# One-hot matrices of a graph kernel made as products of digit factors instead of comparisons

### Which function is being tuned?

```python
# layer 2, over all edges e with src[e], dst[e]
k_e = k[src] + attr @ We
v_e = v[src] + attr @ We
alpha = einsum("ehd,ehd->eh", q[dst], k_e) / sqrt(16)      # 8 heads of 16
attn = softmax of alpha over the edges of each dst
out = segment_sum(attn[:, :, None] * v_e, dst)
# layer 4
x_src, x_dst = x[src] @ W_src + b_src, x[dst] @ W_dst + b_dst
x_edge = concatenate([x[src], x[dst]]) @ W_edge + b_edge
gates = softmax(concatenate([x_src, x_dst, x_edge]) @ W_gate + b_gate)   # 3 gates
out = segment_sum(gates[:, 0:1]*x_src + gates[:, 1:2]*x_dst + gates[:, 2:3]*x_edge, dst)
```

### What was edited?

A place in 0..127 is written as two digits of base 16. The squared distance of an edge's place to a node's number, (a - b)^2 for the high digit plus the same for the low one, is a product of six factor rows for the edges (a^2, a and 1 for each digit) with six for the nodes (1, -2b and b^2). TensorE forms it in bf16 from 6 partitions, in either orientation by swapping the operands, and ScalarE evacuates relu(1 - distance), which is 1 where both digits agree and 0 elsewhere. Four rows of edge factors are written to memory in the setup, and SyncE loads those of a part (4 rows of 512 numbers) ahead of each use: once a part in the gate stage, twice in the attention stage. VectorE's comparison goes in both stages, the four transposes of the one-hot go, and so do the four distances that ScalarE made for the attention sums; in the gate stage ScalarE evacuates two results instead of one. In the attention stage both orientations pass through PSUM bank 1, one after the other. The tail of 40 attention parts after the loop makes its one-hots as before.

```diff
+DIGIT = 16
+FACTORS, EDGE_GIVEN = 6, 4
+EDGE_FACTORS = (64, 96)
+FACTOR_W = PARTS * U * P
...
+        factor_rows = step_rows[:].bitcast(BF16)
+
+        def edge_factors(k, r):
+
+            at = EDGE_FACTORS[k]
+            return factor_rows[at:at + FACTORS, r * U * P:(r + 1) * U * P]
+        node_rows_bf = sb("node_factors", [P, P], BF16)
+
+        def node_factors(k):
+            at = EDGE_FACTORS[k]
+            return node_rows_bf[at:at + FACTORS, :]
...
-        def step_hot(free=lambda i, r: None):
-
-            def step(i, r):
-                free(i, r)
-                nc.vector.tensor_tensor(hot[:, r * U:(r + 1) * U, :], iota[:].unsqueeze(1).broadcast_to((P, U, P)),
-                                        rel_col[:, ds((i * PARTS + r) * U, U)].unsqueeze(2).broadcast_to((P, U, P)),
-                                        ALU.is_equal).then_inc(sem("hot_ready"), 1)
-            return step
...
             def hot_made(self, pe, i, r):

-                pe.wait_ge(sem("hot_ready"), self.hot0 + i * PARTS + r + 1)
+                pe.wait_ge(sem("gate_copied"), 2 * (i * PARTS + r) + 2)
...
+            sp.dma_start(edge_factors(0, r)[0:EDGE_GIVEN, :], d_factor[:, ds(n * (U * P), U * P)]).then_inc(attr_in[r], 16)
...
+            sp.dma_start(edge_factors(1, r)[0:EDGE_GIVEN, :], d_factor[:, ds(m * (U * P), U * P)]).then_inc(value_in[r], 16)
...
-        def hot_act(act, m, r, nth):
-
-            for u in range(U):
-                last = nc.scalar.activation(hot_sum[:, r * U + u, :], iota[:], ACT.Abs, bias=rel_col[:, ds(m * U + u, 1)], scale=-1.0)
-            last.then_inc(sem("hot_distance"), 1)
-            act.wait_ge(sem("hot_distance"), nth)
+        def hot_act(act, m, r):
+
+            wait(act, sem("win_done"), (m - PARTS + 1) * U)
             act.sem_inc(sem("turn"), 1)
-            rows_r = hot_sum[:, r * U:(r + 1) * U, :]
-            nc.scalar.activation(rows_r, rows_r, ACT.Relu, bias=1.0, scale=-1.0).then_inc(sem("hot_by_act"), 1)
+            act.wait_ge(sem("hot_turned"), m + 1)
+            nc.scalar.activation(hot_sum[:, r * U:(r + 1) * U, :], banks(1), ACT.Relu, bias=1.0, scale=-1.0).then_inc(sem("hot_by_act"), 1)
...
-                act.wait_ge(sem("att_turned"), n + 1)
+                act.wait_ge(sem("att_turned"), 2 * n + 1)
                 wait(act, sem("eq_done"), n - RING2 + 1)
                 nc.scalar.activation(attr_t[:, r % RING2], banks(0), ACT.Copy).then_inc(sem("att_copied"), 1)
-                nc.scalar.activation(hot_t[:, r % RING2], banks(1), ACT.Copy).then_inc(sem("att_copied"), 1)
+                act.wait_ge(sem("att_turned"), 2 * n + 2)
+                nc.scalar.activation(hot_t[:, r % RING2], banks(1), ACT.Relu, bias=1.0, scale=-1.0).then_inc(sem("att_copied"), 1)
...
-            def turn(n, whole, r):
-                pe.wait_ge(attr_in[r], 16 * U * (whole + 1))
-                pe.wait_ge(sem("hot_ready"), ATT_HOT0 + n + 1)
+            def turn(n, whole, r, hot_before):
+                pe.wait_ge(attr_in[r], 16 * (U + 1) * (whole + 1))
+                wait(pe, sem("att_copied"), 2 * n - 1)
+                for u in range(U):
+                    last = nc.tensor.transpose(banks(0)[:, u * D:(u + 1) * D], attr[:, r * U + u, :], ident[:])
+                last.then_inc(sem("att_turned"), 1)
                 wait(pe, sem("att_copied"), 2 * n)
+                if summed_in_loop(k, hot_before):
+                    pe.wait_ge(sem("hot_by_act"), hot_before + 1)
+                pe.sem_inc(sem("turn"), 1)
+                nc.tensor.matmul(banks(1), node_factors(0), edge_factors(0, r), start=True, stop=True).then_inc(sem("att_turned"), 1)
+
+            def hot_again(m, whole, r):
+
+                pe.wait_ge(value_in[r], 32 * (whole + 1))
+                pe.sem_inc(sem("turn"), 1)
+                pe.wait_ge(sem("att_copied"), 2 * (m + HOT_BACK + 1))
+                pe.sem_inc(sem("turn"), 1)
                 for u in range(U):
-                    nc.tensor.transpose(banks(0)[:, u * D:(u + 1) * D], attr[:, r * U + u, :], ident[:])
-                for u in range(U):
-                    last = nc.tensor.transpose(banks(1)[:, u * P:(u + 1) * P], hot[:, r * U + u, :], ident[:])
-                last.then_inc(sem("att_turned"), 1)
...
+                last.then_inc(sem("hot_turned"), 1)
...
-            def make_hot(n, r):
-                nc.vector.tensor_tensor(hot[:, r * U:(r + 1) * U, :], iota[:].unsqueeze(1).broadcast_to((P, U, P)),
-                                        rel_col[:, ds(n * U, U)].unsqueeze(2).broadcast_to((P, U, P)),
-                                        ALU.is_equal).then_inc(sem("hot_ready"), 1)
...
+        def gate_sp(sp):
+            def load(i, r):
+                n = i * PARTS + r
+                wait(sp, sem("gate_turned"), n - PARTS + 1)
+                sp.dma_start(edge_factors(0, r)[0:EDGE_GIVEN, :], d_factor[:, ds(n * (U * P), U * P)]).then_inc(attr_in[r], 16)
+            edge_loop(sp, [(0, load)])
...
-                nc.scalar.activation(hot_t[:, r % RING2], banks(0), ACT.Copy).then_inc(sem("gate_copied"), 1)
+                nc.scalar.activation(hot_t[:, r % RING2], banks(0), ACT.Relu, bias=1.0, scale=-1.0).then_inc(sem("gate_copied"), 1)
+                if not isinstance(i, int) or i:
+                    act.wait_ge(sem("win_done"), gate_sums.done0 + U * ((i - 1) * PARTS + r + 1))
+                nc.scalar.activation(hot[:, r * U:(r + 1) * U, :], banks(1), ACT.Relu, bias=1.0, scale=-1.0).then_inc(sem("gate_copied"), 1)
...
-                pe.wait_ge(sem("hot_ready"), GATE_HOT0 + n + 1)
-                wait(pe, sem("gate_copied"), n)
+                pe.wait_ge(attr_in[r], 16 * (U + 1) * TURNS + 16 * (i + 1))
+                wait(pe, sem("gate_copied"), 2 * n)
+                nc.tensor.matmul(banks(0), node_factors(0), edge_factors(0, r), start=True, stop=True)
                 for u in range(U):
-                    last = nc.tensor.transpose(banks(0)[:, u * P:(u + 1) * P], hot[:, r * U + u, :], ident[:])
+                    last = nc.tensor.matmul(banks(1)[:, u * P:(u + 1) * P], edge_factors(0, r)[:, u * P:(u + 1) * P], node_factors(0),
+                                            start=True, stop=True)
                 last.then_inc(sem("gate_turned"), 1)
...
-            edge_loop(dve, [(2, logits), (3, message), (2, gates), (0, step_hot(hot_free)), (4, gate_sums.step_add(dve))])
+            edge_loop(dve, [(2, logits), (3, message), (2, gates), (4, gate_sums.step_add(dve))])
...
+            sp.wait_ge(sem("factors_made"), 1)
+            for k in range(EDGE_GIVEN):
+                sp.dma_start(d_factor[k, :].rearrange("(c p e) -> p c e", p=P, e=P), edge_factor[k]).then_inc(sem("factors_out"), 16)
+            sp.wait_ge(sem("factors_made"), 2)
+            for at in EDGE_FACTORS:
+                sp.dma_start(node_rows_bf[at:at + FACTORS, :], node_factor[0:1, :, :]).then_inc(sem("factors_out"), 16)
...
+            chain.after(nc.vector.tensor_scalar(edge_f[LAST], edge_f[REL], -1.0, float(P), ALU.max, ALU.min))
+            chain.after(nc.vector.tensor_copy(edge_digit_i[0], edge_f[LAST]))
+            chain.after(nc.vector.tensor_scalar(edge_digit_i[1], edge_digit_i[0], DIGIT.bit_length() - 1, None, ALU.arith_shift_right))
+            chain.after(nc.vector.tensor_copy(edge_digit[0], edge_digit_i[1]))
+            chain.after(nc.vector.scalar_tensor_tensor(edge_digit[1], edge_digit[0], -float(DIGIT), edge_f[LAST], ALU.mult, ALU.add))
+            for k in range(2):
+                nc.vector.tensor_tensor(edge_factor[2 * k], edge_digit[k], edge_digit[k], ALU.mult)
+                last = nc.vector.tensor_copy(edge_factor[2 * k + 1], edge_digit[k])
+            last.then_inc(sem("factors_made"), 1)
...
+            nc.vector.memset(factor_rows[EDGE_FACTORS[0]:P, :], 1.0)
+            chain.after(nc.vector.tensor_copy(node_digit_i, iota[:]))
+            chain.after(nc.vector.tensor_scalar(node_digit_i, node_digit_i, DIGIT.bit_length() - 1, None, ALU.arith_shift_right))
+            chain.after(nc.vector.tensor_copy(node_digit[:, 0, :], node_digit_i))
+            chain.after(nc.vector.scalar_tensor_tensor(node_digit[:, 1, :], node_digit[:, 0, :], -float(DIGIT), iota[:], ALU.mult, ALU.add))
+            for k in range(2):
+                nc.vector.memset(node_factor[:, 2 * k, :], 1.0)
+                nc.vector.tensor_scalar(node_factor[:, 2 * k + 1, :], node_digit[:, k, :], -2.0, None, ALU.mult)
+                last = nc.vector.tensor_tensor(node_factor[:, EDGE_GIVEN + k, :], node_digit[:, k, :], node_digit[:, k, :], ALU.mult)
+            last.then_inc(sem("factors_made"), 1)
...
+            dve.wait_ge(sem("factors_out"), 16 * (EDGE_GIVEN + len(EDGE_FACTORS)))
```

More of the change, by code:

```diff
@@ L176, in program @@
         d_reset = scratch("d_reset", (STEP_PAD, P))
+        d_factor = scratch("d_factor", (EDGE_GIVEN, STEP_PAD * P), BF16)
         d_value = scratch("d_value", (P, STEPS, D))
@@ L201, in program @@
```

(48 more changed lines are left out.)

17 lines of the change are left out of this document (7 added, 10 removed).

### What did one profiled run look like?

One profiled execution on the slowest core, in us unless ns is written; L12 is line 12 of the kernel. 1 busy time (PEld: TensorE's weight loads), 2 busy tenths in 40 slices (PEclk: granted clock), 3 DMA queues, 4 the chain that ended last, 5 costly groups with the idle time before them and its releaser, 6 DMA issues.

```text
span 6762.1 us, 92124 instructions
## 1 busy us (share of the span) xinstructions
PE 4012.9 (59%) x23907; PEld 3189.0 (47%) x23908; DVE 3107.9 (46%) x9503; ACT 1333.6 (20%) x3578; POOL 2631.2 (39%) x2604
## 2 busy tenths in 40 slices
PE   0000000079999855666666665699999666666664
PEld 0000000046566655665655655466665655556554
DVE  3343333441221345666566567412313455555556
ACT  0000000110100212433333333300100223232332
POOL 6666666200000055544544543100000355555555
PEclk6555555589999977777777777899999756665655
DMA  9811111046556455655555552355465322233232
GB/s 362 282 51 44 44 44 44 0 155 190 172 189 190 126 165 154 181 159 154 173 156 153 174 156 62 99 191 190 156 192 162 83 79 80 79 81 82 80 81 69
DMA packets 537346, 892.87 MB, mean 132 GB/s; under 512 B 92522, under 2 KB 392140, under 8 KB 530910
## 3 DMA queue, kind: packets, MB, share of 16 engines
q1 hardware_dynamic: 420894, 611.37, 28.4%
q0 software_dynamic: 106912, 224.30, 12.5%
q10 hardware_dynamic: 9376, 55.32, 2.3%
HBM read 732.14 MB, written 158.57 MB: 132 GB/s over the span
## 4 chain that ended last, share of the span: by engine, by line
PE 42%; issue 21%; DVE 17%; another core or an unknown queue 12%; ACT 3%; DVEq 3%; DMA 1%; SPq 0%; ACTq 0%; POOL 0%; POOLq 0%
PE ps L819 24%; DVE work L615 4%; PE ps L1417 3%; PE ps L425 3%; PE ps L1811 3%; PE ps L1010 2%; DVE acc L1461 2%; PE ps L1800 1%; PE ps L1404 1%; PE ps L826 1%; ACT work L1779 1%; PE ps L1406 1%; ACT work L1784 1%; PE ps L1391 1%
## 5 line engine op out<-in xcount | busy, mean ns | idle before, releaser
L1289 POOL DMA_INDIRECT work<-tab_kv,src_col x832 | 855.0, 1028 | 1924.6 <-PE ps L1010 1128.3
L376 POOL DMA_INDIRECT work<-tab_gate,src_col x832 | 799.8, 961 | 1623.4 <-DMA tab_gate<-logits 1024.8
L494 POOL DMA_INDIRECT d_adj<-logits,address x782 | 775.3, 991 | 371.3 <-issue 249.8
L819 PE MATMUL ps<-hw 128*128 128x384 bf16 x5096 | 856.4, 328 | 40.7 <-DVE hw L798 33.3
L819 PE MATMUL ps<-hw,work 128*128 128x384 bf16 x5096 | 845.1, 326 | 0.0
L2106 PE MATMUL ps<-work 128*128 128x49 f32 x2 | 0.6, 418 | 1236.0 <-DVE work L2204 1236.0
L819 PEld LDWEIGHTS ps<-hw 128*128 128x128 bf16 x5096 | 500.9, 98 | 368.0 <-DMA hw<-d_adj 16.9
L864 DVE TENSOR_TENSOR work<-work,ps 128x128 f32 (+1 forms) x208 | 59.9, 288 | 1287.7 <-ACT work L851 1287.0
L819 PEld LDWEIGHTS ps<-hw,work 128*128 128x128 bf16 x5096 | 498.8, 98 | 318.2
L1811 PE MATMUL ps<-logits,work 128*128 x1664 | 346.3, 331 | 492.8 <-ACT work L1779 425.4
L1811 PEld LDWEIGHTS ps<-logits,work 128*128 128x128 f32 x1664 | 329.1, 294 | 571.0 <-issue 571.0
(11 more groups left out here) (419 smaller groups left out, 6882.7 us busy)
## 6 DMA issues: line engine op xcount, KB each, us to landing
hw<-d_adj SPq DMA_DIRECT2D x104, 800.0 KB, 4.3
work<-d_adj SPq DMA_DIRECT2D x104, 800.0 KB, 4.3
d_adj<-acc SPq DMA_DIRECT2D x52, 1568.0 KB
hw<-d_adj SPq DMA_DIRECT2D x104, 768.0 KB, 4.3
work<-d_adj SPq DMA_DIRECT2D x104, 768.0 KB, 4.3
work<-attr_dram SPq DMA_DIRECT2D x832, 64.0 KB
d_value<-work SPq DMA_DIRECT2D x208, 256.0 KB
hw<-d_keys ACTq DMA_DIRECT2D x49, 1024.0 KB
```

Source lines behind the costliest of these rows:

```text
L376: pool.indirect_dma_start(rows[:, r * U + u, 0:width], None, table, bass.IndirectOffsetOnAxis(sources[:, at:at + 1], 0)).then_inc(rows_in[ ...
L494: pool.indirect_dma_start(d_adj, bass.IndirectOffsetOnAxis(address[:, tile:tile + 1], 0), counts[:, tile:tile + 1], None).then_inc(adj_out ...
L819: last = nc.tensor.matmul(at, adj_half[2 * s + hf][:, k, :], xs[:, b, :], start=b == 0, stop=b == BLOCKS - 1)
L1289: pool.indirect_dma_start(rows[:, r * U + at % U, 0:KV], None, tab_kv, bass.IndirectOffsetOnAxis(src_col[:, at:at + 1], 0)).then_inc(rows_ ...
```

### How fast was the old version?

| | before |
|---|---|
| time, median of 3 runs | 6776.02 us (6767.98 to 6784.64) |
| time of the profiled execution | 6764.16 us |
| span in its profile | 6762.1 us |
| mean granted TensorE clock | 0.736 |
| busy PE / PEld / DVE / ACT / POOL | 4012.9 / 3189.0 / 3107.9 / 1333.6 / 2631.2 us |
| chain that ended last | PE 42%, issue 21%, DVE 17%, unknown queue 12%, ACT 3% |
| instructions | 92124 |

### What did the forecast say?

TensorE was taken to have the longest loop in both edge stages, at a clock moving between two levels. About -25 us in each stage, half likely lost, was summed as -25 + 20 (setup), about -5 us: 6770 us, range 6640 to 6870.

### Faster or slower?

The kernel needs nearly the same time, 0.46% more.

| | before | after |
|---|---|---|
| time, median of 10 runs each, same chip | 6771.37 us (6755.16 to 6786.11) | 6804.45 us (6794.67 to 6816.43) |
| ratio after / before, 95% interval | | 1.0046 [1.0033, 1.0059] |
| profiled execution / its span | 6764.16 / 6762.1 us | 6799.57 / 6797.7 us |
| mean granted TensorE clock | 0.736 | 0.721 |
| TensorE's first dense product begins | 1387.4 us | 1389.7 us |

The two profiles differ by 35.6 us. The gate stage alone is 43.2 us longer, the attention stage 5.2 us shorter, and all the rest together 2.4 us shorter.

A forecast was written before the change was run, and what follows sets the result against it.

The forecast's parts named there:

- VectorE's comparison: Both edge stages: one 0.69 us comparison goes from each part; given no time, in attention as it lies under a TensorE wait.
- the price of TensorE's turn: Edge stages: four transposes (1.06 us) out, 1024 bf16 columns (0.9 us) in; about -25 us per stage, half likely lost.
- a reason for a wide range: TensorE's two clock levels make stage times jumpy in both directions; range 6640 to 6870 us.
- The second evacuation of the gate stage: Gate stage: adds about 0.60 us to ScalarE and fits into its idle time.
- The feared cost of one PSUM bank for both attention one-hots: Attention stage, strongest way to slower: TensorE waits out a 0.60 us evacuation in 208 parts, +125 us, 6900 us; slower 0.38.
- The setup: Before the first dense pass: some ten VectorE operations, at most 1.08 us each, and four awaited memory writes; +20 us together.

### Why the prediction of no change was wrong

The forecast's sum came to 6770 us, no change, though it gave slower a chance of 0.38, faster 0.35 and no change 0.27; the kernel took 6804.45 us against 6771.37, a ratio of 1.0046 [1.0033, 1.0059]. The time lay in the forecast's range of 6640 to 6870 us, which is wide enough for most outcomes; the direction was not the forecast's.

**The main cause.** The new products use 6 of TensorE's 128 rows, and a gate stage made of them no longer reaches the full clock: the granted clock was 1.00 for 259 us of this stage before, and 0.50 throughout after but for 5.7 us at its very start. With the gate stage's one-hots put back as before and everything else changed, the kernel took 6779.45 us, ratio 0.9999. That it is the rows was shown with GpSimd's gathers out of the way (the source rows of fixed nodes loaded by SyncE instead): the same five products took the stage 1211.7 us on 6 rows, at full clock for none of it, and 945.5 us on 128 rows of which 122 held zeros, at full clock for 45% of it. With 128 rows a pause of 0.14 us ahead of the first product went too; whether the clock follows the rows themselves or this pause is open.

**The failed step** is the price of TensorE's turn. The turn is what TensorE does in each part for the turned one-hots. The forecast counted columns: four float32 transposes out at 1.06 us, 1024 bf16 columns in at 0.9 us, by a row of 384-column products in the dense passes, so 0.1 to 0.15 us less per part and -25 us in the stage. That row is of products on all 128 rows, in a stage at full clock. In the gate stage the turn itself took 1.03 us and not 0.9, and its weight load was not started ahead of it, which left 0.14 us after the last sum: 5.81 us for an undisturbed part instead of 5.71, +0.10 us, 21 us over 208 parts (the terms of a part, worked out one by one, give 0.11). And the sum had no term for the clock at all. It was named only as a reason for a wide range, in both directions; which way the change would push it was never asked, though this stage was at 0.59 before, a little above the lower level, and so had only that little to lose. The runs put a price on it: the spells of full clock had been worth 0.46 us in each part, 96 us in all.

**Where most of the loss went.** With the gathers replaced, the stage took 1211.7 us with the new products and 1010.1 us with the former transposes: 201.6 us apart, some 23 of them the longer part (5.82 us for 5.71), the rest the clock. In the real kernel only 43.2 us of such a difference appear. TensorE's completions reach ScalarE late there, by up to 9.9 us at one part before and 7.5 after. From the recorded end of the turn to the evacuation the 208 parts took 296 us in all before and 226 after (1.42 and 1.09 us each), and 16 us with SyncE loading the rows. This ate most of what the full clock gave the kernel before: the spells were worth 0.46 us per part, and it waited 0.34 us longer for completions than the changed kernel does. With the turn's +0.11 that makes 0.46 + 0.11 - 0.34 = +0.23 us per part; measured over the whole stage a part grew from 6.60 to 6.81 us, +0.21, the 43.2 us seen. A gate loop of 5.39 us, made by leaving the edge side to VectorE, likewise shortened the stage by only 29 us where 0.42 us in each of 208 parts would be 87. Why the completions are late while GpSimd gathers, and why more so in the faster kernel, is open, and so is how much 128 rows would give with the gathers, which was not tried.

**Idle time of TensorE was not the cause.** With two unused float32 products in its wait it was 86% busy in the gate stage and the clock stayed at 0.50; before, it was 64% busy at 0.59. Four unused bf16 products on 128 rows in the same place left it at 0.50 too. The Trainium skill ("TensorE: Matmul & The Clock Gate", section "Part 1: The HAM clock gate") ties the clock to how busy the engine is. This trace disagrees with that when busy is read from the profile's busy share; without the gathers, with the columns and instructions of the turn equal and only the rows raised to 128, the mean clock in the middle of the stage went from 0.50 to 0.74 while the busy share fell from 82 to about 75%.

**What was right.** VectorE's comparison was worth nothing: with it put back in the gate stage, and only the node side made by a product, an undisturbed part took 5.39 us for 5.81, so it doesn't hold the loop. For the attention stage no run has it apart. The second evacuation of the gate stage fitted into ScalarE's idle time: from the first evacuation to the logits it is 0.95 us before and after. The feared cost of one PSUM bank for both attention one-hots, +125 us, did not show in the time: the attention stage took 1771.4 us instead of 1776.6. The wait itself is there. From 2440 to 4140 us TensorE's node-side product waited 155.2 us, in 28 waits, for ScalarE's evacuation of the other one-hot, while its waits for VectorE's additions before the sums fell from 189.1 to 28.9 us. And the stage spent a share of 0.57 at full clock instead of 0.52, though it has six-row products too; why that share rose, and whether it hides a cost of the bank, wasn't tested. So here the forecast was right in part by luck. The setup was put at +20 us. From the last operation on the edge tables that both kernels have to the first dense product it took 36.2 us after and 26.7 before, so +9.5; the profile after shows some of it:

```profile
1354.70 0.63 DVE L2271 CAST work<-acc 128x896 int32<-128x896 f32 x1
...
1356.68 1.09 DVE L2274 SCALAR_TENSOR_TENSOR hw<-hw,acc 128x896 f32<-128x896 f32 x1
...
1361.01 2.65 SPq L2019 DMA_DIRECT2D d_factor<-hw  x4
1361.46 1.76 DVE L2279 MEMSET step_rows<- 64x2048 bf16 x1 [0.48 <-issue]
...
1364.57 0.28 DVE L2287 TENSOR_TENSOR hw<-hw 128x128 bf16<-128x128 f32 x1
```

VectorE spends 11.2 us on the added operations (1354.05 to 1365.26). Of these some 2.8 lie where it waited for TensorE's turning of the edge tables before, and the trace shows no wait of VectorE for the stores. The forecast's 20 us was thus twice too dear. As the scatter ahead of it ended 7.2 us earlier in this profile, the dense pass began only 2.3 us later.

### What carries over to other kernels?

Price a TensorE product by the row of a product that uses as many of the array's rows, and in a stage that moves between the two clock levels ask which way the change pushes the clock before adding up columns: here the same products took a stage 1211.7 us on six rows and 945.5 us on 128 once nothing else paced it, where the columns saved had been priced at 25 us. If a product with a short contraction sits in a stage that TensorE bounds, padding it to 128 partitions with zero factors is worth a run; here the undisturbed part was no longer for it (5.71 us for 5.82), though with the gathers in place it was not tried. And where a stage is paced by something outside the loop, first take that away in an experiment, or the effect looked for will be hidden: 201.6 us showed as 43.2.

### What did the runs show of the hardware that was not expected?

- In this gate stage the granted clock went with the rows that products use, and not with TensorE's busy time. With gathers: practically none of the stage at full clock with 6 or with 64 rows, also with fillers on 128 rows beside the 6 and 85 to 86% busy, and 19 to 21% with the transposes on 128 rows. Without gathers: 0% on 6 rows, 6% with four 128-row transposes added beside them, 31% with the transposes alone, 45% with the same five products on 128 rows.
- A weight load for a product on 6 or 64 rows that follows float32 products on 128 rows did not start ahead: 2.04 us from the start of the sums to the first product, for 1.90 us with 128 rows. That first load took 0.10 us on 6 or 64 rows and 0.15 us on 128, each at the lower clock; the three last loads of a turn took 0.15 us on 6, 64 and 128 rows alike. The Trainium skill ("TensorE: Matmul & The Clock Gate", section "LDWEIGHTS (loading the stationary operand)") says that a load is priced by its columns and not by its rows. The traces agree for the last three loads, not for the first, and show the rows in when that one starts.
- While GpSimd issued indirect gathers, TensorE's completions came late against the ends in the profile: by up to 10.9 us at one part in the kernel with the gate one-hots as before, and by 203 to 318 us over the parts of a gate stage whose completion is on record. With four whole blocks loaded by SyncE for each part instead it was 3 us. Whether GpSimd's work or the traffic of the gathers does it, no run shows. The profile shows them as waits that "remote" ended, and nothing on TensorE's own line.
